# A four-stage graph network on one core: the last edge stage reordered, and a residual add of the second edge stage moved from VectorE into TensorE's accumulation

## The chip, the cores and the metric

The kernel runs on one core of a Trainium2 chip. The metric is the device time of one execution in microseconds (us). The kernel before takes 3179.11 us (median of 3 runs, 3176.0 to 3180.42). Engines are named as in the profile: PE is the matrix engine (PEld its weight loads), DVE the vector engine, ACT the scalar engine, POOL the engine that also issues the indirect gathers and scatters, SP the engine that issues the plain DMAs.

## The reference

Node features `x` (50000 x 128) pass four graph layers over 25000 edges (`src`, `dst` sorted); each layer's result is added to `x` and layer-normalised. Only rows that are the destination of an edge get a message; all other rows get a constant one. The two layers that the change touches:

```python
# layer 1 (second edge stage): message per edge, summed by destination, two output products, residual, norm
mid = concat(w * xs[src], ...)             # from x @ W_up, radial weights w and unit vectors
out = segment_sum(mid, dst) @ W_out        # (scalars and vectors)
x = layernorm(x + out)

# layer 3 (last stage): edge MLP, gated sum by destination, GRU cell, residual, norm
h = relu(layernorm(concat(x[src], x[dst], attr) @ W1 + b1) * ln_g + ln_b)
agg = segment_sum((h @ W2 + b2) * sigmoid(attr @ gate_w), dst)
r = sigmoid(agg @ Wi_r + bi_r + x @ Wh_r + bh_r)
z = sigmoid(agg @ Wi_z + bi_z + x @ Wh_z + bh_z)
n = tanh(agg @ Wi_n + bi_n + r * (x @ Wh_n + bh_n))
x = layernorm(x + (1 - z) * n + z * x)
```

## The kernel before

The kernel has five stages, one behind the other: all nodes once (as if no edge ended there), and then one stage for each layer over the edges, which are cut into 49 groups of 512 (four tiles of 128 edges). The stages lie at about 30 to 1000 us (nodes), 1000 to 1636 (edge stage 0), 1636 to 2024 (edge stage 1), 2024 to 2396 (edge stage 2) and 2396 to 3168 (edge stage 3, the last). Every engine has its own instruction stream. `pipeline(engine, step, groups, lag)` writes a stage as a loop of steps: in step t, `at(k, stage)` runs `stage` for group t-k. So the order of the `at` calls is the order in which an engine works, k says how many steps behind an operation runs, and an engine that waits inside a step holds up all that is written behind it. Buffers come in pairs (u = group mod 2); `reuse` makes a writer wait for the last reader of group g-2. PSUM banks are `ps[u][0]` to `ps[u][3]`.

**Edge stage 1**, group g. POOL gathers four tiles of source rows (`gather_src`, L837) and, later in its step, computes a reciprocal root (`rsqrt`, L775 and L777) and `s1_redirect` (L883). PE transposes the rows (`s1_tr`) into bank 0, ACT copies them out, PE multiplies them by `wup` (`s1_up`) into bank 1. DVE makes messages of it (`s1_messages`, L1873 to L1899). PE sums them by destination within a tile (`sum_runs`, L1248), DVE carries sums over tile borders (`carry`, L1779), PE multiplies by the two halves of `wo` (`s1_h`, L1313, L1314) into bank 1, DVE adds the rows of x loaded to `bC` (`s1_y`, L1905, into `bA2`) and takes the moments of `bA2` (`statistics` L1610, `aggregate` L1619), POOL takes the root, DVE the shift (L1840), ACT writes the normalised rows (`x_of`, L979), and SP stores them (L631). In a DVE step the messages of group t-1, `s1_y` of t-2 and then `carry` of t-1 stand one behind the other, so DVE waits in `carry` for the product that PE makes of the messages of the same step.

**Last stage**, group g. POOL gathers four tiles (`gather_src`), takes two roots (`rsqrt` for the group four steps back and for that two steps back) and scatters four tiles of results (`scatter`, L867), one behind the other. PE's step is: `s3_h` for t-2 (L1395 to L1397: edge MLP), `s3_gates` for t-3 (L1407 to L1416: gate products of `sums` a and of the transposed x, and a short product of nine rows for each bias), `s3_trs` and `s3_tr` for t-1 (transposes into banks 0 and 1), `s3_tr4` for t-3 (L1143 on `bE2`: the result back to rows), and `sum_runs` for t-2 (L1248). DVE and ACT between them run the chain of the gates for t-3: tanh for r (L1111), a bias pass for n's hidden part (L1113), `s3_rh` (L2027), tanh for z (L1117), `s3_ya` (L2031), `s3_ni` (L2036), tanh for n (L1122), `s3_yb` (L2040), `s3_yt` (L2046); and for t-2 the norm of h: `moments` (L1610, L1619), `scaled_by` (L1645), `s3_y` (L1652), `s3_relu` (L1102, L1105) and `carry` (L1779). The sigmoids are written as tanh of the half argument, and the result as twice its value, which the last norm takes out again (its epsilon is four times larger).

Of the kernel before, what the change touches and what calls it, by code (L numbers as in the profile page):

```python
# [27 lines left out]
ALU = mybir.AluOpType  # L28
# [5 lines left out]
G = 4  # L34
# [24 lines left out]
SCALED = 31  # L59
# [14 lines left out]
def build(nc, A, O):  # L74
    with ExitStack() as ctx:
# [110 lines left out]
        brz = sb("brz", [D, 3])  # L186

# [215 lines left out]
        def reuse_dma(eng, sem, u, use, each=16, stand=False):  # L403
# [5 lines left out]
            else:  # L409
# [25 lines left out]
               for k in range(4)]  # L435
# [5 lines left out]
        s1 = signals("redirect=gelu tr xt up rh m0b m1 vr vr01 vr012 m2 h_mm y st1 mv1 var1 rs1 shift x", E)  # L441
# [4 lines left out]
                                       "r_tanh z_tanh hn rh ni n ya yb yt tr4 st2 mv2 var2 rs2 shift x", E)  # L446
# [48 lines left out]
        def _(sp):  # L495
# [194 lines left out]
            pipeline(sp, s1_step, EDGE_GROUPS, 3, -2)  # L690
# [57 lines left out]
        def _(pool):  # L748
# [93 lines left out]
            def gather_src(k, table_, free):  # L842

                def stage(g, u, use):
                    apart(pool, *segd[k]["idx_in"][u](16 * (use + 1)))
                    reuse(pool, free, g, stand=True)
                    if k == 1:
                        reuse(pool, s1["redirect"], g, stand=True)
                    gather(table_, bW if k == 1 else bA, 0, segd[k]["src_in"], u)
                return stage  # L850
# [39 lines left out]
            pipeline(pool, s1_step, EDGE_GROUPS, 3, -1)  # L890
# [26 lines left out]
        def _(act):  # L917
# [163 lines left out]
            pipeline(act, s1_step, EDGE_GROUPS, 3)  # L1081
# [56 lines left out]
        def _(pe):  # L1138
# [161 lines left out]
            def s1_tr(g, u, use):  # L1300
                pe.wait_ge(*segd[1]["src_in"][u](16 * G * (use + 1)))
                reuse(pe, s1["xt"], g)
                transposes(ps[u][0], wide[u]).then_inc(s1["tr"].sem, 1)

            def s1_up(g, u, use):
                pe.wait_ge(*s1["xt"](g + 1))
                reuse(pe, s1["y"], g)
                rows_by(ps[u][1], xt[u], wup[:, :]).then_inc(s1["up"].sem, 1)

            def s1_h(g, u, use):  # L1310
                pe.wait_ge(*seg[1]["sums"](SUMS[1] * (g + 1)))
                for j in range(G):
                    pe.matmul(ps[u][1][:, j, :], sums[0][u][:, j, :], wo[0][:, :], start=True, stop=False)  # L1313
# [3 lines left out]
            def s1_step(at):  # L1317
                at(2, s1_h)
# [4 lines left out]
            pipeline(pe, s1_step, EDGE_GROUPS, 2)  # L1323
# [54 lines left out]
            def s3_tr(g, u, use):  # L1378
# [4 lines left out]
                reuse(pe, s3["r_tanh"], g)  # L1383
# [39 lines left out]
            def s3_step(at):  # L1423
# [12 lines left out]
        def _(dve):  # L1436
# [102 lines left out]
            scaled(dve.tensor_tensor(brz[:, :], bih[:, :], bhh[:, :], ALU.add))  # L1539
# [596 lines left out]
```

## Time and profile before

| | us |
|---|---|
| median of 3 runs | 3179.11 |
| profiled execution | 3169.55 |
| its span, first to last instruction | 3167.8 |
| PE busy | 2498.7 (79%) |
| DVE busy | 2445.7 (77%) |
| POOL busy | 2456.0 (78%) |
| ACT busy | 1624.0 (51%) |
| mean granted clock of PE, share of full speed | 0.891 |

The profile is of one execution. Busy times are over the whole span and add up stages with different limits; what holds one stage up is read from the order of its instructions over one step. The granted clock has two levels, 2.4 GHz (1.0) and 1.2 GHz (0.5); a share between them is a mean over a stretch. A line's bracket says how long the engine sat idle before it and what ended that.

### The profile page before, as it was taken

The page shows a single profiled execution, that of the slowest core. Times are in us where ns is not written, and L with a number is a line of the kernel's source. Part 1 is how long each engine was busy: PE and PEld are TensorE (multiplying, and loading weights), DVE is VectorE, ACT ScalarE, POOL GpSimd, SP SyncE. Part 2 cuts the span into 40 slices and gives each one's busy share as a digit, 9 for nine tenths or more (in the row PEclk, how much of TensorE's full clock was granted, in tenths as well). Part 3 has the DMA queues.
Part 4 walks back from the last instruction along what each step waited for, and adds up shares of the span by engine and source line. Part 5 has one row for each costly group of instructions (what it writes and reads, how often), then busy time and mean ns, then how long its engine had stood idle before and what let it go on. Part 6 is the DMA issues. An engine that isn't in the chain of part 4 may idle for free.

```text
span 3167.8 us, 65443 instructions
## 1 busy us (share of the span) xinstructions
PE 2498.7 (79%) x13118; PEld 1748.3 (55%) x13118; DVE 2445.7 (77%) x9774; ACT 1624.0 (51%) x3588; POOL 2456.0 (78%) x2712
## 2 busy tenths in 40 slices
PE   3899989989987666666657777677775999999996
PEld 2666666666664444444437666555554565655653
DVE  6999999999996877787759999677774666666664
ACT  2877777777775444444432233244442444444443
POOL 8999999999996777777767777588884676777764
PEclk9999999999997655655659999899996999999998
DMA  4444444444444666666647777556663233333331
GB/s 112 150 150 158 150 147 161 150 147 159 151 147 139 174 174 182 180 178 182 181 143 195 195 196 197 145 160 167 165 164 84 75 84 85 84 93 84 92 86 38
DMA packets 461507, 451.82 MB, mean 143 GB/s; under 512 B 141083, under 2 KB 317584, under 8 KB 461455
## 3 DMA queue, kind: packets, MB, share of 16 engines
q1 hardware_dynamic: 414605, 366.94, 38.1%
q0 software_dynamic: 43968, 83.05, 10.5%
q10 hardware_dynamic: 2882, 1.28, 0.2%
q14 instruction: 37, 0.30, 0.0%
q8 instruction: 15, 0.25, 0.0%
HBM read 243.70 MB, written 214.95 MB: 145 GB/s over the span
## 4 chain that ended last, share of the span: by engine, by line
POOL 12%; issue 11%; PE 10%; DVE 10%; ACT 3%; DMA 2%; DVEq 1%; POOLq 1%; SPq 0%; ACTq 0%
POOL bA L837 6%; PE ps L1248 4%; DVE sums L1779 3%; POOL rstd L785 2%; ACT bF L979 2%; POOL rstd L777 1%; POOL out L867 1%; PE ps L1143 1%; POOL bW L837 1%; DVE bE L1652 1%; DVE stats L1610 1%; DVE ps L2040 1%; DVE bE L2046 1%; ACT gn L1122 1%; ACT bE L1105 1%
## 5 line engine op out<-in xcount | busy, mean ns | idle before, releaser
L837 POOL DMA_INDIRECT bA<-x_table,idx x392 | 379.6, 968 | 134.6 <-issue 108.8
L1779 DVE SCALAR_TENSOR_TENSOR sums<-mask,sums,ps 128x128 f32<-128x128 bf16 x980 | 309.7, 345 | 162.4 <-PE ps L1248 145.8
L988 ACT ACTIVATE square<-ps 128x512 f32<-128x512 f32 x294 | 177.5, 604 | 304.4 <-PE ps L1275 179.9
L867 POOL DMA_INDIRECT out<-bF,scat x196 | 196.1, 1000 | 143.4 <-ACT bF L979 98.6
L785 POOL TENSOR_TENSOR rstd<-mv,neg_half 128x4 f32<-128x4 f32 x245 | 260.6, 1064 | 27.1 <-DVE mv L1627 23.9
L1073 ACT COPY xt<-ps 128x512 f32<-128x512 f32 x196 | 114.0, 582 | 306.9 <-PE ps L1143 277.6
L777 POOL TENSOR_TENSOR rstd<-vv,neg_half 128x4 f32<-128x4 f32 x245 | 250.3, 1022 | 20.4
L837 POOL DMA_INDIRECT bW<-x_table,idx x196 | 192.7, 983 | 92.9 <-issue 46.7
L867 POOL DMA_INDIRECT x_table<-bW,scat x196 | 199.7, 1019 | 67.3 <-issue 57.3
L837 POOL DMA_INDIRECT bA<-in_x,idx x196 | 189.4, 966 | 60.0 <-issue 57.5
L1248 PE MATMUL ps<-bS,bA 128*128 128x128 f32 x784 | 144.3, 341 | 90.6 <-DMA bA<-x_table,idx 48.2
L1184 PE MATMUL ps<-center,bG 128*128 128x128 f32 x784 | 159.1, 285 | 71.4 <-DVE bG L1689 65.8
L1610 DVE BATCH_NORM_STATS2 stats<-bA 128x6 f32<-128x128 f32 x980 | 210.4, 277 | 3.5
L1111 ACT ACTIVATE gr<-ps,brz 128x512 f32<-128x512 f32 x49 | 33.7, 687 | 340.7 <-PE ps L1409 340.7
L1627 DVE TENSOR_REDUCE mv<-square 128x4 f32<-128x516 f32 (+1 forms) x294 | 197.6, 672 | 9.9 <-ACT square L988 9.9
L1248 PEld LDWEIGHTS ps<-bS,bA 128*128 128x128 f32 x784 | 125.1, 242 | 139.8 <-issue 105.5
L1149 PEld LDWEIGHTS ps<-center,gel 128*128 128x128 f32 x1176 | 147.3, 197 | 77.1 <-ACT gel L994 76.6
L1619 DVE BATCH_NORM_AGGREGATE mv<-stats 128x2 f32<-128x6 f32 x1764 | 166.1, 157 | 27.4
L1273 PE MATMUL ps<-bias,ones 3*128 3x512 bf16 x98 | 57.9, 591 | 153.0 <-DVE sums L1779 150.9
L1149 PE MATMUL ps<-center,gel 128*128 128x128 f32 x1176 | 170.3, 289 | 1.6 <-ACT gel L994 1.6
L1184 PEld LDWEIGHTS ps<-center,bG 128*128 128x128 f32 x784 | 118.8, 191 | 88.5 <-DVE bG L1689 87.3
L807 POOL TENSOR_TENSOR rstd<-vv,neg_half 128x8 f32<-128x8 f32 x98 | 161.1, 1644 | 8.2
(321 smaller groups left out, 7840.5 us busy)
## 6 DMA issues: line engine op xcount, KB each, us to landing
x_table<-bF SPq DMA_DIRECT2D x196, 256.0 KB, 2.0
x_table<-bW SPq DMA_DIRECT2D x98, 264.0 KB, 2.3
bA<-in_x SPq DMA_DIRECT2D x98, 256.0 KB
x_table<-bD SPq DMA_DIRECT2D x98, 256.0 KB, 2.4
out<-bO SPq DMA_DIRECT2D x98, 256.0 KB
mask<-goes_on_line SPq DMA_DIRECT2D x196, 128.0 KB
bS<-same_run SPq DMA_DIRECT2D x98, 256.0 KB
bC<-x_table SPq DMA_DIRECT2D x98, 256.0 KB
```

What stands on the lines that cost most here:

```text
L777: pool.tensor_tensor(rstd[n][u][:, 0, :], vv[n][u][:, 0, :], neg_half[:, 0:G], ALU.pow).then_inc(s[f"rs{m}"].sem, 1)
L785: pool.tensor_tensor(rstd[n][u][:, 0, :], values(n, u), neg_half[:, 0:G], ALU.pow).then_inc(s[f"rs{m}"].sem, 1)
L837: pool.indirect_dma_start(out=buf[u][:, j, :], out_offset=None, in_=table_, in_offset=bass.IndirectOffsetOnAxis(ap=idx[u][:, col + j:col + ...
L867: pool.indirect_dma_start(out=table_, out_offset=bass.IndirectOffsetOnAxis(ap=scat[u][:, j:j + 1], axis=0), in_=buf[u][:, j, :], in_offset ...
L988: act.activation(target[u][:, :, 0:D], ps[u][source][:, :, :], ACT.Square, scale=scale).then_inc(done.sem, 1)
L1149: last = pe.matmul(target[:, j, :], source_t[:, j, :], weights, start=start, stop=stop)
L1184: pe.matmul(ps[u][3][:, j, :], bG[u][:, j, :], center[:, :], start=True, stop=False)
L1248: last = pe.matmul(ps[u][bank][:, j, :], messages[u][:, j, h * D:(h + 1) * D], bS[u][:, j, :], start=True, stop=True)
L1610: last = dve.bn_stats(stats[n][u][:, j, :], source[u][:, j, :])
L1619: last = dve.bn_aggr(mv[n][u][:, j, :], stats[n][u][:, j, :])
L1627: dve.tensor_reduce(mv[n][u][:, :, 1], squares[u][:, :, 0:width], mybir.AxisListType.X, ALU.add).then_inc(s[f"mv{m}"].sem, 1)
L1779: dve.scalar_tensor_tensor(sums[h][u][:, j, :], mask[u][:, j, :], before, ps[u][b][:, j, :], ALU.mult, ALU.add).then_inc(s["sums"].sem, 1)
```

## The change

Edge stage 1: the rows of x are added by PE, as a product with the identity that starts `s1_h`'s accumulation; `s1_y` and its buffer go, the moments and `x_of` read the PSUM bank; `s1_up` writes bank 0; `carry` runs one step behind the messages and all behind it one step later (lag 4); SP loads the radial weights a step earlier. Last stage: real sigmoids with a whole bias (`brz_full`) in place of tanh, n's hidden bias added within `s3_rh` and the ACT pass for it dropped; the three short bias products come first in `s3_gates`, then r, n's two parts, z; the wait for y stands ahead of all of them; in `s3_tr` the four short products come ahead of the four long ones; `sum_runs` comes ahead of `s3_tr4`; n ahead of z on ACT and `s3_ni` ahead of `s3_ya` on DVE; POOL's fourth gather comes behind the two roots. The core of the diff:

```diff
 # edge stage 1: SP, POOL, ACT
-                reuse(sp, s1["y"], g)
+                reuse(sp, s1["h_mm"], g)                       # s1_x_load
-                at(0, s1_w_load)
                 at(1, s1_x_load)
-                at(3, edge_store(s1["x"], x2_table, s1d["x_st"]))
+                at(-1, s1_w_load)
+                at(4, edge_store(s1["x"], x2_table, s1d["x_st"]))
-                at(3, rsqrt(0, s1, 1, 1.0, LN_EPS))
+                at(4, rsqrt(0, s1, 1, 1.0, LN_EPS))
-                at(3, x_of(0, s1, 1, 1, bF, bA2, s1d["x_st"]))
+                at(4, x_of(0, s1, 1, 1, bF, [ps[u][1] for u in range(U)], s1d["x_st"]))
 # PE
-                reuse(pe, s1["xt"], g)
+                reuse(pe, s1["m2"], g)                         # s1_tr
-                reuse(pe, s1["y"], g)
-                rows_by(ps[u][1], xt[u], wup[:, :]).then_inc(s1["up"].sem, 1)
+                rows_by(ps[u][0], xt[u], wup[:, :]).then_inc(s1["up"].sem, 1)
             def s1_h(g, u, use):
                 pe.wait_ge(*seg[1]["sums"](SUMS[1] * (g + 1)))
+                pe.wait_ge(*s1d["x_in"][u](16 * (use + 1)))
+                reuse(pe, s1["x"], g)
                 for j in range(G):
-                    pe.matmul(ps[u][1][:, j, :], sums[0][u][:, j, :], wo[0][:, :], start=True, stop=False)
+                    pe.matmul(ps[u][1][:, j, :], ident[:, :], bC[u][:, j, :], start=True, stop=False)
+                    pe.matmul(ps[u][1][:, j, :], sums[0][u][:, j, :], wo[0][:, :], start=False, stop=False)
                     last = pe.matmul(ps[u][1][:, j, :], sums[1][u][:, j, :], wo[1][:, :], start=False, stop=True)
-                at(2, s1_h)
+                at(3, s1_h)
 # DVE
                 at(1, s1_messages)
-                at(2, s1_y)
-                at(2, statistics(0, bA2, s1, 1, s1["y"]))
-                at(3, shift(0, s1, 1))
-                at(2, aggregate(0, s1, 1))
-                at(1, carry(1, [2, 3], s1["h_mm"]))
+                at(2, carry(1, [2, 3], s1["h_mm"]))
+                at(4, shift(0, s1, 1))
+                at(3, statistics(0, bank(1), s1, 1, s1["h_mm"]))
+                at(3, aggregate(0, s1, 1))
 # last stage: POOL
-                at(0, gather_src(3, x3_table, s3["trs"]))
-                at(4, rsqrt(1, s3, 2, 1.0, 4.0 * LN_EPS))
+                at(0, gather_src(3, x3_table, s3["trs"], range(0, G - 1)))
+                at(4, rsqrt(1, s3, 2, 1.0, LN_EPS))
                 at(2, rsqrt(0, s3, 1, 1.0, LN_EPS))
+                at(0, gather_src(3, x3_table, s3["trs"], range(G - 1, G)))
                 at(4, scatter(3, out, bF, s3["x"]))
 # ACT
-                act.activation(flat(gr[u]), flat(ps[u][1]), ACT.Tanh, bias=brz[:, 0:1], scale=0.5)
-                act.wait_ge(*s3["n_mm"](g + 1))
-                act.activation(flat(ps[u][0]), flat(ps[u][0]), ACT.Identity, bias=bhh[:, 2:3])
+                act.activation(flat(gr[u]), flat(ps[u][1]), ACT.Sigmoid, bias=brz_full[:, 0:1])
-                act.activation(flat(ps[u][2]), flat(ps[u][2]), ACT.Tanh, bias=brz[:, 1:2], scale=0.5)
+                act.activation(flat(ps[u][2]), flat(ps[u][2]), ACT.Sigmoid, bias=brz_full[:, 1:2])
                 at(3, s3_gates)
                 at(4, x_of(1, s3, 2, 3, bF, [ps[u][3] for u in range(U)], None))
+                at(3, s3_n)
                 at(3, s3_z)
                 at(2, s3_relu)
-                at(3, s3_n)
 # PE: s3_tr, s3_gates, order of the step
                 for j in range(G):
-                    pe.matmul(ps[u][1][:, j, :], bC[u][:, j, :], bS[u][:, j, :], start=True, stop=False)
-                    last = pe.matmul(ps[u][1][:, j, :], tail[u][:, j, :], in_tail[u][:, tile_edges(j)], start=False, stop=True)
+                    pe.matmul(ps[u][1][:, j, :], tail[u][:, j, :], in_tail[u][:, tile_edges(j)], start=j == 0, stop=False)
+                for j in range(G):
+                    last = pe.matmul(ps[u][1][:, j, :], bC[u][:, j, :], bS[u][:, j, :], start=False, stop=j == G - 1)
+                pe.wait_ge(*s3d["gs_in"][u](16 * (use + 1)))
+                pe.wait_ge(*s3["y"](g + 1))
                 pe.wait_ge(*seg[3]["sums"](SUMS[3] * (g + 1)))
-                pe.matmul(flat(ps[u][1]), wih[:, 0:D], a, start=True, stop=False)
+                for n, bank_ in enumerate((1, 2, 3)):
+                    pe.matmul(flat(ps[u][bank_]), b2ih9[:, n, :], gs, start=True, stop=False)
                 pe.matmul(flat(ps[u][1]), whh[:, 0:D], x, start=False, stop=False)
-                pe.matmul(flat(ps[u][1]), b2ih9[:, 0, :], gs, start=False, stop=True).then_inc(s3["r_mm"].sem, 1)
+                pe.matmul(flat(ps[u][1]), wih[:, 0:D], a, start=False, stop=True).then_inc(s3["r_mm"].sem, 1)
                 pe.matmul(flat(ps[u][0]), whh[:, 2 * D:3 * D], x, start=True, stop=True).then_inc(s3["n_mm"].sem, 1)
...
+                at(2, sum_runs(3, bE, [3], s3["relu"], s3["x"]))
                 at(3, s3_tr4)
-                at(2, sum_runs(3, bE, [3], s3["relu"], s3["x"]))
 # DVE: s3_rh, order of the step
-                dve.scalar_tensor_tensor(flat(bG[u]), flat(gr[u]), 1.0, flat(ps[u][0]), ALU.add, ALU.mult)
+                dve.scalar_tensor_tensor(flat(bG[u]), flat(ps[u][0]), bhh[:, 2:3], flat(gr[u]), ALU.add, ALU.mult)
...
                 at(2, s3_y)
+                at(3, s3_ni)
                 at(3, s3_ya)
-                at(3, s3_ni)
```

## Rows read from the trace of the kernel before

**Rows 1.** Windows by stage (length, busy us of PE, PEld, DVE, ACT, POOL, clock, DMA)
```profile
1636.00:2024.00 388.00, 272.35 (x2156) 250.85 (x2156) 328.63 (x1277) 109.42 (x245) 267.31 (x345) 0.96 0.69 184
2396.00:3168.00 772.00, 691.74 (x3290) 431.34 (x3290) 487.03 (x1831) 319.24 (x735) 507.37 (x590) 0.93 0.30 81
```

**Rows 2.** Timeline of POOL, edge stage 1 (start, length, engine, line, operation)
```profile
1682.03 1.07 POOL L837 DMA_INDIRECT bW<-x_table,idx  x1 [1.44 <-DMA idx<-in_edge_idx]
...
1696.37 1.07 POOL L837 DMA_INDIRECT bW<-x_table,idx  x1 [0.79 <-POOL src_all L883]
...
1992.14 1.07 POOL L837 DMA_INDIRECT bW<-x_table,idx  x1 [0.82 <-POOL src_all L883]
```

**Rows 3.** Timeline, DVE's lines of two steps, edge stage 1
```profile
1800.54 2.16 DVE L1779 SCALAR_TENSOR_TENSOR sums<-mask,sums,ps 128x128 f32<-128x128 bf16 x8 [0.53 <-PE ps L1248]
...
1807.64 2.15 DVE L1779 SCALAR_TENSOR_TENSOR sums<-mask,sums,ps 128x128 f32<-128x128 bf16 x8 [0.42 <-PE ps L1248]
...
1812.68 0.68 DVE L1905 TENSOR_TENSOR bA<-ps,bC 128x512 f32<-128x512 f32 x1
...
1815.28 2.16 DVE L1779 SCALAR_TENSOR_TENSOR sums<-mask,sums,ps 128x128 f32<-128x128 bf16 x8 [0.53 <-PE ps L1248]
```

**Rows 4.** One line's instructions, last stage (count, least, median, most ns, first and last start)
```profile
L2027 DVE SCALAR_TENSOR_TENSOR bG<-gr,ps x49: 686/689/690, 2442.4 to 3142.3; 128x512 f32<-128x512 f32 x49
```

**Rows 5.** Timeline of POOL, last stage
```profile
2808.37 1.08 POOL L867 DMA_INDIRECT out<-bF,scat  x1 [1.47 <-ACT bF L979]
...
2813.59 1.01 POOL L837 DMA_INDIRECT bA<-x_table,idx  x1 [0.30 <-issue]
...
2817.42 0.94 POOL L837 DMA_INDIRECT bA<-x_table,idx  x1 [0.31 <-DVE mv L1619]
2818.40 0.21 POOL L775 TENSOR_SCALAR vv<-mv 128x4 f32<-128x4 f32 x1
...
2820.10 1.01 POOL L777 TENSOR_TENSOR rstd<-vv,neg_half 128x4 f32<-128x4 f32 x1
2822.57 1.08 POOL L867 DMA_INDIRECT out<-bF,scat  x1 [1.46 <-ACT bF L979]
...
2838.24 1.08 POOL L867 DMA_INDIRECT out<-bF,scat  x1 [2.87 <-ACT bF L979]
```

**Rows 6.** Timeline of the same step, last stage: PE, ACT and DVE
```profile
2812.13 0.65 PE L1143 MATMUL ps<-ident,bE 128*128 128x128 f32 x4 [0.83 <-DVE bE L2046]
...
2812.62 1.08 PE L1248 MATMUL ps<-bS,bE 128*128 128x128 f32 x8
...
2813.54 0.39 PE L1395 MATMUL ps<-w1a,xt 128*128 128x128 f32 x2
...
2816.22 1.02 PE L1407 MATMUL ps<-sums,wih 128*128 128x512 f32 x2
...
2818.04 0.39 PE L1409 MATMUL ps<-gsum,b2ih 9*128 9x512 bf16 x1
...
2818.35 1.12 PE L1410 MATMUL ps<-xt,whh 128*128 128x512 f32 x2
2818.54 0.69 ACT L1111 ACTIVATE gr<-ps,brz 128x512 f32<-128x512 f32 x1 [6.62 <-PE ps L1409]
...
2819.51 0.66 ACT L1113 ACTIVATE ps<-ps,bhh 128x512 f32<-128x512 f32 x1 [0.29 <-PE ps L1410]
...
2821.31 1.13 DVE L1652 SCALAR_TENSOR_TENSOR bE<-ps,rstd,row_ln_b 128x128 f32<-128x128 f32 x4 [0.33 <-POOL rstd L777]
...
2822.78 1.28 ACT L1105 ACTIVATE bE<-bE,gate_t 128x128 f32<-128x128 f32 x4
```

**Rows 7.** The alternating products of `s3_tr`, timeline of PE
```profile
2823.78 0.49 PE L1385 MATMUL ps<-bS,bC 128*128 128x128 f32 x2
...
2824.36 0.49 PE L1385 MATMUL ps<-bS,bC 128*128 128x128 f32 x2
```

**Rows 8.** Table loads of ACT, groups by line (count, busy us, mean ns)
```profile
L1050 ACT ACT_TABLE_LOAD x26 | 33.4, 1283 | 0.1
```

More of the change, by code:

```diff
@@ L58 @@
 assert EARLY == U and EARLY * EDGE_GROUPS == NODE_GROUPS
-SCALED = 31
+SCALED = 32
 SUMS = (G, 2 * G, G, G)
@@ L186, in build @@
         brz = sb("brz", [D, 3])
+        brz_full = sb("brz_full", [D, 3])
         m0 = sb("m0", [2 * NB, 2 * H1])
@@ L840, in gather, with gather_src @@
                     ).then_inc(done[u].sem, 16)
-            def gather_src(k, table_, free):
+            def gather_src(k, table_, free, tiles=range(G)):
                 def stage(g, u, use):
[L845 to L849, printed above, removed]
+                    if tiles[0] == 0:
+                        apart(pool, *segd[k]["idx_in"][u](16 * (use + 1)))
+                        reuse(pool, free, g, stand=True)
+                        if k == 1:
+                            reuse(pool, s1["redirect"], g, stand=True)
+                    gather(table_, bW if k == 1 else bA, 0, segd[k]["src_in"], u, tiles)
                 return stage
@@ L886, in s1_step @@
                 at(-1, gather_src(1, x1_table, s1["tr"]))
[L887 removed]
+                at(4, rsqrt(0, s1, 1, 1.0, LN_EPS))
                 at(0, s1_redirect)
[L890 removed]
+            pipeline(pool, s1_step, EDGE_GROUPS, 4, -1)
             slots_done(pool, 1)
@@ L1110, in s3_gates @@
                 reuse(act, s3["rh"], g)
-                act.activation(flat(gr[u]), flat(ps[u][1]), ACT.Tanh, bias=brz[:, 0:1], scale=0.5).then_inc(s3["r_tanh"].sem, 1)
-                act.wait_ge(*s3["n_mm"](g + 1))
-                act.activation(flat(ps[u][0]), flat(ps[u][0]), ACT.Identity, bias=bhh[:, 2:3]).then_inc(s3["hn"].sem, 1)
+                act.activation(flat(gr[u]), flat(ps[u][1]), ACT.Sigmoid, bias=brz_full[:, 0:1]).then_inc(s3["r_gate"].sem, 1)
             def s3_z(g, u, use):
                 act.wait_ge(*s3["z_mm"](g + 1))
-                act.activation(flat(ps[u][2]), flat(ps[u][2]), ACT.Tanh, bias=brz[:, 1:2], scale=0.5).then_inc(s3["z_tanh"].sem, 1)
+                act.activation(flat(ps[u][2]), flat(ps[u][2]), ACT.Sigmoid, bias=brz_full[:, 1:2]).then_inc(s3["z_gate"].sem, 1)
             def s3_n(g, u, use):
@@ L1321, in s1_step @@
                 at(0, s1_up)
-            pipeline(pe, s1_step, EDGE_GROUPS, 2)
+            pipeline(pe, s1_step, EDGE_GROUPS, 3)
             slots_done(pe, 1)
@@ L1539, in _ @@
             scaled(dve.tensor_tensor(brz[:, :], bih[:, :], bhh[:, :], ALU.add))
+            scaled(dve.tensor_tensor(brz_full[:, :], bih[:, :], bhh[:, :], ALU.add))
             scaled(dve.tensor_scalar(wup[:, :], wup[:, :], s_up, None, ALU.mult))
@@ L1873, in s1_messages @@
                 dve.tensor_copy(rh[u][:, :, :], rhat[:, tiles_of(g), :]).then_inc(s1["rh"].sem, 1)
-                wv, up, md = bB[u], ps[u][1], mid[u]
+                wv, up, md = bB[u], ps[u][0], mid[u]
                 unit = rh[u][:, :, :].unsqueeze(3).broadcast_to((P, G, 3, MUL))
@@ L1899, in s1_messages @@
                 dve.tensor_tensor(md[:, :, MUL:2 * MUL], wv[:, :, 3 * MUL:4 * MUL], rq[u][:, :, :], ALU.mult).then_inc(s1["m2"].sem, 1)
-            def s1_y(g, u, use):
-                dve.wait_ge(*s1["h_mm"](g + 1))
-                dve.wait_ge(*s1d["x_in"][u](16 * (use + 1)))
-                reuse(dve, s1["x"], g)
-                dve.tensor_tensor(bA2[u][:, :, :], ps[u][1][:, :, :], bC[u][:, :, :], ALU.add).then_inc(s1["y"].sem, 1)
             def s1_step(at):
                 at(1, s1_messages)
-                at(2, s1_y)
-                at(2, statistics(0, bA2, s1, 1, s1["y"]))
-                at(3, shift(0, s1, 1))
-                at(2, aggregate(0, s1, 1))
-                at(1, carry(1, [2, 3], s1["h_mm"]))
-            pipeline(dve, s1_step, EDGE_GROUPS, 3)
+                at(2, carry(1, [2, 3], s1["h_mm"]))
+                at(4, shift(0, s1, 1))
+                at(3, statistics(0, bank(1), s1, 1, s1["h_mm"]))
+                at(3, aggregate(0, s1, 1))
+            pipeline(dve, s1_step, EDGE_GROUPS, 4)
             dve.wait_ge(*su["g_in"](16))
@@ L2024, in s3_rh @@
             def s3_rh(g, u, use):
-                dve.wait_ge(*s3["r_tanh"](g + 1))
-                dve.wait_ge(*s3["hn"](g + 1))
-                dve.scalar_tensor_tensor(flat(bG[u]), flat(gr[u]), 1.0, flat(ps[u][0]), ALU.add, ALU.mult).then_inc(s3["rh"].sem, 1)
+                dve.wait_ge(*s3["r_gate"](g + 1))
+                dve.wait_ge(*s3["n_mm"](g + 1))
+                dve.scalar_tensor_tensor(flat(bG[u]), flat(ps[u][0]), bhh[:, 2:3], flat(gr[u]), ALU.add, ALU.mult).then_inc(s3["rh"].sem, 1)
             def s3_ya(g, u, use):
-                dve.wait_ge(*s3["z_tanh"](g + 1))
-                dve.scalar_tensor_tensor(flat(bD[u]), flat(ps[u][2]), 3.0, flat(xt3[u]), ALU.add, ALU.mult).then_inc(s3["ya"].sem, 1)
+                dve.wait_ge(*s3["z_gate"](g + 1))
+                dve.scalar_tensor_tensor(flat(bD[u]), flat(ps[u][2]), 1.0, flat(xt3[u]), ALU.add, ALU.mult).then_inc(s3["ya"].sem, 1)
             def s3_ni(g, u, use):
@@ L2035, in s3_ni @@
                 dve.wait_ge(*s3["in_mm"](g + 1))
-                dve.scalar_tensor_tensor(flat(ps[u][3]), flat(bG[u]), 0.5, flat(ps[u][3]), ALU.mult, ALU.add).then_inc(s3["ni"].sem, 1)
+                dve.tensor_tensor(flat(ps[u][3]), flat(bG[u]), flat(ps[u][3]), ALU.add).then_inc(s3["ni"].sem, 1)
             def s3_yb(g, u, use):
```

18 lines of the change are left out of this document (7 added, 11 removed).

## The prediction

> **What bounds the kernel now.** I read the busy table by stage first, then, inside the two stages that the change touches, one step of each engine's timeline, and last the idle times in the brackets. Shares of busy time decide nothing here; what counts is the length of a step and which engine goes through it without a wait.
>
> Edge stage 1 takes 388 us for 49 groups [rows 1]. POOL's first gather of a group gives the pace: from the seventh group (1682.03) to the ninth (1696.37) two steps take 14.34, 7.17 us each, with nothing but fixed overheads between POOL's instructions; from there to the last (1992.14) forty steps take 295.77, 7.39 each [rows 2]. So POOL alone could do 7.17, and something slower holds it. That is DVE with PE: two DVE steps take 14.74 us, of which it waits 0.42 + 0.53 for PE's sums of the messages it has just made [rows 3]. The rest, 13.79, is 6.90 us of own work a step.
>
> The last stage takes 772 us [rows 1]. The 49 gate products on DVE lie between 2442.4 and 3142.3 [rows 4]: 48 steps of 14.58 us. Two loops close there. The first is POOL's: scatters 2808.37 to 2813.59 (5.22), gathers and the start of the roots to 2818.40 (4.81), two roots to 2821.11 (2.71), and then an idle 1.46 until ACT's rows are there; next scatter 2822.57, 14.20 in all [rows 5]. The second runs over all engines: `s3_tr4`, `sum_runs`, `s3_h`, `s3_gates`, r, n's bias pass, `s3_rh`, `s3_y`, relu, n, `s3_yb`, `s3_yt` and back to `s3_tr4` [rows 6]. It closes in the same step, with 0.33 before `s3_y` as a wait for POOL's root, so without POOL it would have about 13.9. The mean is 0.38 above 14.20 because in some steps PE falls to half clock: the step that follows takes 2838.24 - 2822.57 = 15.67, 1.47 longer [rows 5]; 0.38 / 1.47 is one step in four. The stage's mean granted clock is 0.93 [rows 1].
>
> **Edge stage 1, part by part.** `s1_y` goes: 0.68 us of DVE a step [rows 3]. `carry` one step behind the messages takes the two waits away (0.48 a step), since PE's sums are then a step old. DVE's own work becomes 6.90 - 0.68 = 6.2. PE gets four products with the identity: twelve products of that size take 16.22 - 13.54 = 2.68 [rows 6], so 0.9 more on 272.35 / 49 = 5.6 [rows 1], 6.5 in all. Both are below POOL's 7.17, so POOL ends the step and most of the gain on DVE is hidden. New waits: `s1_h` now waits for `x_of` two groups back, with the transposes, `sum_runs` and `s1_up` queued behind it on PE; it is covered by the 0.7 that PE has left in 7.17, and beyond that it would cost one for one. `s1_tr` waits for messages two groups back, a step old by then. SP's radial load moves a step earlier behind a wait on messages; mask, rows and store behind it are wanted a step or more later. Moments from PSUM, and ACT's pass from PSUM, are taken at nothing: the trace has the same two operations on PSUM in the last stage. Sum: 7.39 - 7.17 = 0.22 on 40 steps, -9 us (bounds 0, if POOL's pace late in the stage is its own, and -9), and +1 for the longer drain (one more step of lag, but the same chain for the last group): **-8**.
>
> **Last stage, the all-engine loop.** Counted from the start of `s3_tr4`, T:
> - `s3_tr4` 0.49 (12.13 to 12.62), then `s3_h` 2.68: T+3.17. `sum_runs` no longer stands between them; its 0.92 (12.62 to 13.54) comes at the end of the loop instead. No gain by itself.
> - Three short bias products: 0.31 each (18.04 to 18.35), 0.93; they were one ahead of r before, so +0.62 on this path. Alone, one costs 0.31 with a change of type on both sides; three in a row may cost less. I take 0.31 (bounds 0 and 0.31 each). T+4.10.
> - r's two products, 1.82 / 2 = 0.91 each (16.22 to 18.04): n's hidden product starts at T+5.92, and who reads it starts 1.16 later (18.35 to 19.51): T+7.08. r itself (0.69) is done by T+6.9. The bias pass on ACT (0.66 and a handover of 0.12) is gone from the path: `s3_rh` reads PSUM at once, with the bias as a scalar, at the same 0.69 [rows 4, 6].
> - `s3_rh` 0.69, `s3_y` 1.13, then `s3_ni` 0.69 in front of `s3_ya`, n 0.67, z 0.67 (each 512-column pass of ACT or DVE in rows 6 takes 0.66 to 0.69), the gate copy 0.2 (an estimate: relu starts 0.34 after `s3_y`'s end, 22.44 to 22.78, with copy and handover between), relu 1.28, `sum_runs` 0.92: 6.25. Handovers between engines, 0.1 each at three places: 0.3.
> - Next T: 7.08 + 6.25 + 0.3 = **13.6**. `s3_yb` and `s3_yt` (two passes, 1.4 from n's and z's end) run beside relu and are done at about 13.2, before `sum_runs` is.
>
> Every number of that list is from rows 6. `s3_tr` gets shorter: four alternations of 0.58 each (23.78 to 24.36) [rows 7], of which 0.22 is the long pair. That is up to 1.4 us less PE work, but it lies in the stretch in which PE waits for relu anyway (from about T+11 to T+12.6), so I count nothing; without that cover it would be worth its 1.4.
>
> **Last stage, POOL's loop.** The scatters keep 5.22, three gathers and the start of the first root take 3.83 (13.59 to 17.42) less 0.3 plus 0.02, about 3.55, two roots 2.71, the fourth gather 1.26 and a gap of 0.3: 13.0 [rows 5]. The 1.46 of idle is filled with the fourth gather; ACT's rows (ready about T+8.3) come before it ends, so no wait takes its place. The fourth gather moves past both roots: its rows are wanted by `s3_trs` a whole step later. So POOL needs 13.0 and the other loop 13.6; POOL's first root starts about T+4.5, the second ends near T+7.2, and `s3_y` wants it at T+7.8. SP waits for `sum_runs` and n's products as before; both come at the same place of the step or earlier.
>
> The gain undisturbed is 14.2 - 13.6 = 0.6, over 48 steps **-29 us**, with the half-clock steps left as frequent as they are. Bounds: 13.0 gives -58, 14.2 gives 0.
>
> **Tables and setup.** The Sigmoid needs its table once: a load takes 1.28 [rows 8], **+1**. The whole bias is one tiny DVE operation among the constants, under the loads: 0.
>
> **Sum.** -8 - 29 + 1 = -36 on the profiled 3169.55 (span 3167.8 and 1.75 around it). The runs shown have a median 9.6 above that execution; I carry the difference over: 3179.1 - 36 = **3143**.
>
> **The rivals.**
> *A, slower: the half clock spreads.* Each half-clock step costs 1.47 [rows 5]. In the last stage PE's idle stretch before `sum_runs` grows to about 1.6 us (before `s3_tr4` it was 0.83 [rows 6]). If every step then fell to half clock for a while, the step would be 13.6 + 1.47 = 15.07 against 14.58: +0.49 x 48 = +24, with edge stage 1 and the table 3179 + 17 = 3196. It turns slower from 0.98 / 1.47, two steps in three. Against it: the slow `s3_tr` is denser now, and edge stage 1 runs at 0.96 with PE busy for 272 of 388 us, the last stage at 0.93 with 692 of 772 [rows 1]. Chance 0.08.
> *B, slower: table switches.* If Sigmoid and Tanh did not share a table, two loads a step would lie on the chain (ahead of n and ahead of z): 2 x 1.28 = 2.57, a step of 16.5 with the half-clock share, +94 - 8: 3265. No row shows whether they share; edge stage 0 pays a load per switch, 26 on each of its two lines [rows 8], while tanh, relu, copies and scaled passes of the last stage run with none. Chance 0.04. The Trainium skill, page "ScalarE: Activation LUTs", section "Table sets: the hidden batching unit", warns to group calls by set, but lists tanh among the members of the sigmoid set; by that list the load comes once. No trace so far shows this pair, and the page's figure for a switch, about 2.7 us, would make rival B twice as dear.
> *C, faster: POOL's floor.* If the short products and handovers cost less than I count, the loop falls to POOL's 13.0: 48 x 1.2 = -58, with the rest 3114; without half-clock steps up to 18 less, 3096. Chance 0.13.
> *D, the last stage does not move:* the step stays at 14.2 because the second root reaches `s3_y` later than I place it, or ACT's order (relu behind z) costs what n's earlier place gives. Only edge stage 1 is left: 3171. Chance 0.14.
>
> **How the numbers follow.** The forecast (last stage 13.3 to 14.0 undisturbed, 3125 to 3165) has 0.61. The range reaches into C and D and leaves out A and B: 3100 to 3176. A measurement of this kernel can tell about 0.2% (6 us) from no change. Faster by more: the forecast, C and half of D, 0.81; within: half of D, 0.07; slower: A and B, 0.12.
>
> **What would show it.** In edge stage 1: POOL's gathers 7.2 apart with no wait on DVE, DVE no longer waiting for PE before `carry`, idle DVE time of about 1 us a step. In the last stage: gate products 13.6 apart in undisturbed steps, scatters behind the fourth gather without the 1.46 of idle, `s3_tr4` behind `sum_runs` with no wait for `s3_yt`, PE waiting for relu, no table load after the first. I am wrong if gathers stay 7.39 apart, if POOL waits for ACT's rows again, or if the granted clock of the last stage falls well below 0.93.

## The result, and the profile after

The changed kernel takes 3100.76 us (median of 4 runs, 3095.37 to 3104.01) where the kernel before, run beside it, takes 3177.9: a ratio of 0.9755, interval 0.9738 to 0.9772, or -77 us. The forecast was -36. The sign and the two stages were right, the size was not.

The profiled execution took 3095.37 us, its span is 3093.58, 74.2 less than before. Windows of the changed kernel: edge stage 1, the last stage, and a middle piece of the last stage (columns as in [rows 1]):

```profile
1636.00:2017.00 381.00, 301.09 (x2552) 290.27 (x2550) 301.27 (x1228) 102.30 (x245) 262.09 (x346) 0.97 0.66 189
2391.00:3094.00 703.00, 613.42 (x3290) 407.23 (x3290) 481.23 (x1831) 278.87 (x687) 510.41 (x590) 0.96 0.33 88
2500.00:3050.00 550.00, 508.79 (x2792) 340.31 (x2791) 399.96 (x1529) 235.41 (x583) 425.56 (x492) 1.00 0.36 94
```

The middle piece in the kernel before, same view:

```profile
2500.00:3050.00 550.00, 521.64 (x2529) 327.52 (x2529) 366.99 (x1382) 244.69 (x565) 387.07 (x450) 0.97 0.31 85
```

The granted clock of that piece rose from 0.97 to 1.00: the changed kernel has no half-clock step there, while the kernel before has twelve half-clock stretches between its third and its last step.

**Edge stage 1.** POOL's first gathers of four groups in the middle of the stage, changed kernel (timeline of POOL; to be read against [rows 2]):

```profile
1801.76 1.07 POOL L838 DMA_INDIRECT bW<-x_table,idx  x1 [0.82 <-POOL src_all L885]
...
1808.93 1.04 POOL L838 DMA_INDIRECT bW<-x_table,idx  x1 [0.79 <-POOL src_all L885]
...
1816.09 1.07 POOL L838 DMA_INDIRECT bW<-x_table,idx  x1 [0.81 <-POOL src_all L885]
...
1823.27 1.05 POOL L838 DMA_INDIRECT bW<-x_table,idx  x1 [0.79 <-POOL src_all L885]
```

Three steps take 21.51 us, 7.17 each: POOL's own pace, now kept to the end of the stage but for one longer step (8.99). From the ninth group's first gather to the last group's, forty steps take 289.08 us, where it was 295.77. DVE in these steps (timeline of DVE, against [rows 3]):

```profile
1805.50 2.16 DVE L1784 SCALAR_TENSOR_TENSOR sums<-mask,sums,ps 128x128 f32<-128x128 bf16 x8
1808.10 0.16 DVE L1845 SCALAR_TENSOR_TENSOR shifts<-mv,rstd 128x4 f32<-128x4 f32 x1 [0.45 <-POOL rstd L778]
...
1812.22 2.15 DVE L1784 SCALAR_TENSOR_TENSOR sums<-mask,sums,ps 128x128 f32<-128x128 bf16 x8
1815.24 0.16 DVE L1845 SCALAR_TENSOR_TENSOR shifts<-mv,rstd 128x4 f32<-128x4 f32 x1 [0.86 <-POOL rstd L778]
```

`carry` (the line with `sums`) no longer has a bracket: no wait for PE. DVE's two idle times are waits for POOL's root, 0.45 + 0.86 in two steps. The new wait of `s1_h` for `x_of` shows on PE as 46.6 us in 40 steps (waits of PE, 1700 to 1990 us: total, times, longest):

```profile
PE ps L1316 <- ACT bF L982: 46.6, 40, 2.9
```

That is 1.17 us a step, and the gathers stay 7.17 apart all the same.

**Last stage.** The gate product's line (one line's instructions, against [rows 4]):

```profile
L2025 DVE SCALAR_TENSOR_TENSOR bG<-ps,bhh,gr x49: 750/751/752, 2432.0 to 3068.9; 128x512 f32<-128x512 f32 x49
```

48 steps in 636.9 us, 13.27 each, where it was 14.58. They are even: the median is 13.26, and none is longer than that by 1 us or more. POOL in one step (timeline, against [rows 5]):

```profile
2805.23 1.02 POOL L869 DMA_INDIRECT out<-bF,scat  x1 [0.59 <-issue]
...
2810.43 0.99 POOL L838 DMA_INDIRECT bA<-x_table,idx  x1 [0.30 <-issue]
...
2814.01 0.19 POOL L776 TENSOR_SCALAR vv<-mv 128x4 f32<-128x4 f32 x1
...
2815.69 1.01 POOL L778 TENSOR_TENSOR rstd<-vv,neg_half 128x4 f32<-128x4 f32 x1
2816.88 1.07 POOL L838 DMA_INDIRECT bA<-x_table,idx  x1 [0.18 <-issue]
2818.48 1.02 POOL L869 DMA_INDIRECT out<-bF,scat  x1 [0.53 <-issue]
```

The fourth gather fills the old idle time before the scatters. What is left there is 0.53, against 0.30 between POOL's other transfers. ACT's rows (L982 in the next view) end at 2816.08 + 1.50 = 2817.58, and the scatter starts 0.90 later. In the kernel before the distance is the same, 2820.14 + 1.51 = 2821.65 to the scatter at 2822.57 [rows 5], by this line (timeline of ACT):

```profile
2820.14 1.51 ACT L979 ACTIVATE bF<-ps,shifts,rstd 128x128 f32<-128x128 f32 x4
```

So the scatter still follows ACT's rows. Between 2500 and 3050 us the distance is 0.86 to 1.02 in every step of every kernel below. The chain through PE, ACT and DVE in the same step and in the end of the one ahead (timeline, against [rows 6]):

```profile
2803.10 0.75 DVE L2025 SCALAR_TENSOR_TENSOR bG<-ps,bhh,gr 128x512 f32<-128x512 f32 x1 [0.63 <-PE ps L1417]
2803.77 1.12 DVE L1657 SCALAR_TENSOR_TENSOR bE<-ps,rstd,row_ln_b 128x128 f32<-128x128 f32 x4
2804.80 0.69 DVE L2034 TENSOR_TENSOR ps<-bG,ps 128x512 f32<-128x512 f32 x1
2805.52 0.69 ACT L1123 ACTIVATE gn<-ps,bih 128x512 f32<-128x512 f32 x1 [1.19 <-DVE ps L2034]
2806.10 0.65 ACT L1118 ACTIVATE ps<-ps,brz_full 128x512 f32<-128x512 f32 x1
2806.67 0.19 ACT L1105 COPY gate_t<-gates 128x4 f32 x1
2806.90 1.28 ACT L1108 ACTIVATE bE<-bE,gate_t 128x128 f32<-128x128 f32 x4
2808.30 1.15 PE L1249 MATMUL ps<-bS,bE 128*128 128x128 f32 x8 [0.89 <-ACT bE L1108]
2809.29 0.60 PE L1144 MATMUL ps<-ident,bE 128*128 128x128 f32 x4
2812.65 0.82 PE L1414 MATMUL ps<-gsum,b2ih 9*128 9x512 bf16 x3
2813.40 1.12 PE L1415 MATMUL ps<-xt,whh 128*128 128x512 f32 x2
2816.08 1.50 ACT L982 ACTIVATE bF<-ps,shifts,rstd 128x128 f32<-128x128 f32 x4
2816.36 0.75 DVE L2025 SCALAR_TENSOR_TENSOR bG<-ps,bhh,gr 128x512 f32<-128x512 f32 x1 [0.59 <-PE ps L1417]
```

From gate product to gate product 13.26 us, with PE's wait for relu (0.89) where the prediction put it. The only load on the gates' lines (groups by line):

```profile
L1114 ACT ACT_TABLE_LOAD x1 | 1.3, 1283 | 0.0
```

**Where the time went.** Edge stage 1: the first gather of the tails behind it starts 6.9 us earlier (2398.07 to 2391.20). Last stage: 699.9 - 636.9 = 62.9. Of these, (14.20 - 13.27) x 48 = 45 are the undisturbed step, and 0.38 x 48 = 18 the half-clock steps that are gone. The 14.20 is read from one step; with the mean step of b_trs_twice below, which has no half-clock stretch, 14.15, the two shares are 42 and 21. The other 4 or so lie ahead of the first gate product and in the drain. They aren't the change's to claim: the first gate product starts at 2432.0 here and at 2442.8 in a_tr_alternating, whose stages up to there are the same.

### The profile page after: what moved, and what is told of

Read it like the earlier page. It is cut to its first block and busy times, and to the rows that moved or that the text cites. A ratio compares the mean times of both kernels' runs of the same rounds, so it can differ in the third digit from the quotient of the medians.

```text
span 3093.6 us, 66093 instructions
## 1 busy us (share of the span) xinstructions
PE 2444.4 (79%) x13510; PEld 1760.7 (57%) x13510; DVE 2411.5 (78%) x9726; ACT 1575.0 (51%) x3540; POOL 2456.0 (79%) x2712
## 5 line engine op out<-in xcount | busy, mean ns | idle before, releaser
L982 ACT ACTIVATE bF<-ps,shifts,rstd 128x128 f32<-128x128 f32 x392 | 146.9, 458 | 91.4 <-DVE shifts L1845 91.4
L1114 ACT ACTIVATE gr<-ps,brz_full 128x512 f32<-128x512 f32 x49 | 33.7, 687 | 311.4 <-PE ps L1416 311.4
L1615 DVE BATCH_NORM_STATS2 stats<-bA 128x6 f32<-128x128 f32 x784 | 167.4, 276 | 1.8
```

The lines of the kernel that those rows point to most:

```text
L1615: last = dve.bn_stats(stats[n][u][:, j, :], source[u][:, j, :])
```

## The experiments

The experiments ran in three batches, each beside the kernel before (3178.61, 3170.37 and 3172.45 us), so the ratios are what compares. "Step" is the distance of gate products in the last stage, its median free of half-clock steps where those are few. "Stretches" are those at half clock in the trace between the third and the last step; the last step itself, in which several kernels have one more, the changed one too, is left out.

| kernel | us | ratio (interval) | mean step | median | stretches |
|---|---|---|---|---|---|
| before | | 1 | 14.58 | 14.30 | 12 |
| after | 3100.76 | 0.9755 (0.9738 to 0.9772) | 13.27 | 13.26 | 0 |
| a_stage1_before | 3108.07 | 0.9776 (0.976 to 0.9793) | 13.22 | 13.27 | 0 |
| a_tr_alternating | 3102.22 | 0.9760 (0.9744 to 0.9776) | 13.22 | 13.26 | 0 |
| a_tr4_first | 3138.99 | 0.9879 (0.9863 to 0.9896) | 13.94 | 13.76 | 3 |
| a_gathers_together | 3176.63 | 0.9998 (0.9988 to 1.0009) | 14.86 | 14.23 | 19 |
| b_fourth_gather | 3136.42 | 0.9896 (0.988 to 0.9913) | 13.94 | 13.90 | 0 |
| a_gathers_filler | 3141.03 | 0.9903 (0.9886 to 0.992) | 14.17 | 14.23 | 0 |
| a_hn_pass | 3137.29 | 0.9890 (0.987 to 0.9909) | 14.08 | 13.92 | 5 |
| a_z_first | 3139.14 | 0.9906 (0.9889 to 0.9922) | 14.06 | 13.92 | 0 |
| a_gate_copy_early | 3093.87 | 0.9748 (0.9734 to 0.9763) | 13.15 | 13.09 | 0 |
| a_gates_old | 3193.77 | 1.0056 (1.0033 to 1.0078) | 15.29 | 14.60 | 22 |
| b_tr_dense | 3171.84 | 0.9997 (0.9986 to 1.0007) | 14.58 | 14.30 | 12 |
| b_trs_twice | 3153.89 | 0.9943 (0.9925 to 0.9961) | 14.15 | 14.13 | 0 |

Names with a_ are the changed kernel with one part undone or altered, those with b_ the kernel before with one part alone.

**a_stage1_before**: the whole of edge stage 1 as before; of its edit, the core:

```diff
+                dve.tensor_tensor(bA2[u][:, :, :], ps[u][1][:, :, :], bC[u][:, :, :], ALU.add).then_inc(s1["y"].sem, 1)
...
-                    pe.matmul(ps[u][1][:, j, :], ident[:, :], bC[u][:, j, :], start=True, stop=False)
...
-                at(2, carry(1, [2, 3], s1["h_mm"]))
+                at(1, carry(1, [2, 3], s1["h_mm"]))
```

> The changed kernel with edge stage 1 as it was before (the add on VectorE, lag 3). Theory: stage 1 gave 7 us (gathers 7.17 instead of 7.39 apart), all else came from the last stage, so 3101 + 7 = 3108, last-stage step 13.27 and clock 1.00 there unchanged. Rival: the fuller PE of stage 1 also keeps the clock up later; then half-clock steps return in the last stage and it takes 3125.

3108.07, and 7.43 us a message step where the changed kernel has 7.16. The stage is worth 0.9776 - 0.9755, 6.7 us, and the median step of the last stage stays. The two intervals overlap, so the times alone do not separate this from nothing. The gathers do: their forty steps from the ninth group to the last take 288.9 to 290.0 us in all nine kernels with the new stage, and 295.6 to 296.7 in the five with the old one.

**a_tr_alternating**: `s3_tr` in its old order.

```diff
+                    pe.matmul(ps[u][1][:, j, :], bC[u][:, j, :], bS[u][:, j, :], start=True, stop=False)
+                    last = pe.matmul(ps[u][1][:, j, :], tail[u][:, j, :], in_tail[u][:, tile_edges(j)], start=False, stop=True)
```

> The changed kernel with the short and long products of s3_tr alternating again. Theory 1 (the alternation was what let PE fall to half clock): about one step in four is 1.5 us longer again, clock 0.97, 3101 + 18 = 3119. Theory 2 (it was tr4's place ahead of the sums): clock stays 1.00 and the extra PE time (1.0 us) hides in PE's wait for relu (1.1 to 1.3 us): 3101 to 3105.

No difference that the times show. PE's wait for relu shows where the 0.7 us a step lies (waits of PE in 2500 to 3050 us: total, times, longest). The changed kernel:

```profile
PE ps L1249 <- ACT bE L1108: 39.5, 40, 1.1
```

The same wait in a_tr_alternating:

```profile
PE ps L1249 <- ACT bE L1108: 12.0, 41, 0.4
```

The wait shrinks from 0.99 to 0.29 a time, and the step stays.

**a_tr4_first**: `s3_tr4` ahead of `sum_runs` again, on PE.

```diff
+                at(3, s3_tr4)
                 at(2, sum_runs(3, bE, [3], s3["relu"], s3["x"]))
-                at(3, s3_tr4)
```

> The changed kernel with s3_tr4 ahead of sum_runs again. Both theories: the loop gets longer, since PE waits for s3_yt and then still has the sums (0.92) before s3_h: about +0.65 a step, 13.9, +31: 3132. Theory 2 (this order let PE fall to half clock): 18 more, 3150, clock 0.97. Theory 1: 3132 and clock 1.00.

The median step is 0.50 longer, and a few half-clock steps are back.

**a_gathers_together**: all four gathers ahead of the roots again.

```diff
-                at(0, gather_src(3, x3_table, s3["trs"], range(0, G - 1)))
+                at(0, gather_src(3, x3_table, s3["trs"]))
...
-                at(0, gather_src(3, x3_table, s3["trs"], range(G - 1, G)))
```

> The changed kernel with all four gathers of the last stage ahead of the roots again. POOL theory (the scatter-gather-root-rows loop set 14.2 before): 5.2 + 4.84 + 1.33 + 0.4 + 1.5 + 0.9 = 14.2 a step, +0.9 x 48: 3144. All-engine theory (the loop over PE, ACT and DVE alone sets the step and POOL has slack): 13.3 a step, 3101.

The undisturbed step is 14.23, as POOL's order makes it, and the old idle time is back (timeline of POOL):

```profile
2806.40 1.01 POOL L778 TENSOR_TENSOR rstd<-vv,neg_half 128x4 f32<-128x4 f32 x1
2808.87 1.08 POOL L869 DMA_INDIRECT out<-bF,scat  x1 [1.47 <-ACT bF L981]
```

But the whole gain goes, not the part expected: 19 half-clock stretches, and the clock of the middle piece falls to 0.92 (windows):

```profile
2500.00:3050.00 550.00, 488.75 (x2462) 339.00 (x2462) 357.95 (x1360) 209.66 (x513) 378.57 (x440) 0.92 0.32 84
```

**b_fourth_gather**: in the kernel before, only the fourth gather moved behind the roots.

```diff
-                at(0, gather_src(3, x3_table, s3["trs"]))
+                at(0, gather_src(3, x3_table, s3["trs"], range(0, G - 1)))
...
+                at(0, gather_src(3, x3_table, s3["trs"], range(G - 1, G)))
```

> The kernel before with one edit alone: the fourth gather of the last stage behind the two roots. Theory (POOL's loop set the 14.2 and the all-engine loop needs about 13.9 without POOL): 0.3 a step less, -15, and -33 if the half-clock steps go as well: 3145 to 3164. Rival (this move alone is the key): most of the gain, under 3130.

One move on POOL gives 33 us. The undisturbed step falls only from about 14.15 to 13.90, 12 us in 48 steps; 13.9 is what the prediction gave the all-engine loop of before without POOL. The half-clock stretches, the other 21, are all gone, at a clock of 1.00 (windows):

```profile
2500.00:3050.00 550.00, 529.98 (x2661) 325.72 (x2660) 384.61 (x1464) 255.84 (x588) 410.71 (x476) 1.00 0.33 91
```

**a_gathers_filler**: as a_gathers_together, with `s3_tr`'s products done twice over.

```diff
+                for again_ in range(2):
                     for j in range(G):
                         pe.matmul(ps[u][1][:, j, :], tail[u][:, j, :], in_tail[u][:, tile_edges(j)], start=j == 0, stop=False)
...
```

> The changed kernel with the four gathers together, and PE doing the products of s3_tr twice (1.3 us more work in the stretch in which it waits for relu). Theory (with POOL at 14.2 a step PE idles longer, and that brings the half clock): clock back to 1.00, step 14.2, 3146. Rival (the half clock does not hang on PE's idle stretch): as without the filler, 3177.

More work on PE makes the kernel 30 us faster than a_gathers_together by the ratios. The undisturbed step is the same 14.23, but no step falls to half clock (windows):

```profile
2500.00:3050.00 550.00, 530.50 (x3047) 361.86 (x3046) 377.38 (x1437) 221.49 (x537) 398.89 (x465) 1.00 0.33 89
```

So POOL's order costs the step 0.97, 47 us in 48 steps, and the other 30 that a_gathers_together loses are the clock.

**a_hn_pass**: ACT's bias pass on n's hidden product back on the chain.

```diff
+                act.wait_ge(*s3["n_mm"](g + 1))
+                act.activation(flat(ps[u][0]), flat(ps[u][0]), ACT.Identity, bias=bhh[:, 2:3]).then_inc(s3["hn"].sem, 1)
...
+                dve.tensor_tensor(flat(bG[u]), flat(ps[u][0]), flat(gr[u]), ALU.mult).then_inc(s3["rh"].sem, 1)
```

> The changed kernel with the bias pass for n's hidden part on ACT again (0.66 and a handover ahead of s3_rh). All-engine loop theory: +0.75 a step, 14.0, 3137; with half-clock steps back up to 3155. Rival (POOL alone sets 13.27): under 3110.

The step's median is 0.66 longer, one pass of ACT, and five half-clock stretches are back.

**a_z_first**: z and relu ahead of n on ACT, `s3_ya` ahead of `s3_ni` on DVE.

```diff
-                at(3, s3_n)
                 at(3, s3_z)
                 at(2, s3_relu)
+                at(3, s3_n)
...
-                at(3, s3_ni)
                 at(3, s3_ya)
+                at(3, s3_ni)
```

> The changed kernel with the old order of the gates on ACT and DVE: z and relu ahead of n, s3_ya ahead of s3_ni. sum_runs comes 0.45 earlier, but s3_yt and with it s3_tr4 about 0.8 later: step 14.0, 3137. Rival (order does not matter, relu is what PE waits for): 13.0 to 13.3, 3090 to 3101.

Again 0.66, without a half-clock stretch.

**a_gates_old**: the old order of `s3_gates`, with n's input product last; of its edit, the core:

```diff
-                for n, bank_ in enumerate((1, 2, 3)):
-                    pe.matmul(flat(ps[u][bank_]), b2ih9[:, n, :], gs, start=True, stop=False)
...
+                pe.matmul(flat(ps[u][3]), wih[:, 2 * D:3 * D], a, start=True, stop=False)
+                pe.matmul(flat(ps[u][3]), b2ih9[:, 2, :], gs, start=False, stop=True).then_inc(s3["in_mm"].sem, 1)
```

> The changed kernel with the products of s3_gates in the order of before: r, its short bias product, n's hidden product, z with its bias, and last n's input product with its bias. Theory 1 (the new order pays by bringing n's input product forward): counted from s3_tr4, the hidden product is ready 0.5 to 0.6 earlier, but the input product only at about T+9.8 (3.17 + 2.13 + 0.91 + 2.13 + 1.22 and 0.25), where s3_ni starts at T+8.77 in the changed kernel; n, z, relu and the rest follow, so the step is 14.3, +1.05 x 48 = +50 us, ratio 0.991, and more if half-clock stretches come back. Theory 2 (what the new order costs in three bias products ahead of r is all that it does): the step is 0 to 0.5 shorter, 13.0 to 13.3, ratio 0.971 to 0.976.

Theory 1, and dearer: 14.60 and 22 half-clock stretches, slower than the kernel before. DVE now waits for that product (waits of DVE, 2500 to 3050 us), 1.58 a time:

```profile
DVE ps L2035 <- PE ps L1421: 55.4, 35, 1.6
```

**a_gate_copy_early**: the small copy of the gates ahead of r on ACT.

```diff
-                act.copy(gate_t[u][:, :], gates[:, tiles_of(g)]).then_inc(s3["gcol"].sem, 1)
...
+                at(2, s3_gcol)
                 at(3, s3_gates)
```

> The changed kernel with ScalarE's small copy of the four gates (0.20 us, just ahead of relu) issued before the tanh and sigmoid passes of the step, so that it is no longer between z and relu. Theory 1 (the step of 13.27 us in the changed kernel is the all-engine loop: z, gate copy, relu, sum_runs, s3_tr4, s3_h, r and back): the step falls by 0.23 (copy start to relu start, 2820.01 to 2820.24) to 13.04, which is also about the 13.0 that POOL's own loop needs; 48 steps give -11 us, ratio to before 0.972. Theory 2 (POOL's loop sets the step, 13.25 in the trace): the step stays at 13.27 and the ratio at 0.9755; POOL's gap of 0.53 ahead of the first scatter stays.

The median step falls by 0.17 of the 0.23, which the POOL theory has no place for, so it is the all-engine loop that sets 13.27. The ratio is the lowest of all, but its interval overlaps the changed kernel's: the gain of some 6 us that the steps show is not separated from none by the times.

**b_tr_dense** and **b_trs_twice**: the kernel before, with `s3_tr` in its new order, and with the transposes of `s3_trs` done twice.

```diff
+                    pe.matmul(ps[u][1][:, j, :], tail[u][:, j, :], in_tail[u][:, tile_edges(j)], start=j == 0, stop=False)
+                for j in range(G):
+                    last = pe.matmul(ps[u][1][:, j, :], bC[u][:, j, :], bS[u][:, j, :], start=False, stop=j == G - 1)
```

```diff
+                transposes(ps[u][0], bA[u])
                 transposes(ps[u][0], bA[u]).then_inc(s3["trs"].sem, 1)
```

> The kernel before with s3_tr alone changed: the four short products together and the eight long ones behind them, 1.4 us less TensorE work a step. Undisturbed steps stay at 14.2 in every theory, since POOL sets them. Theory 1 (half-clock stretches come from the time that TensorE waits in a step): its wait ahead of s3_tr4 grows from 0.75 to up to 2.1 us, the stretches become more (13 in before, 19 in the changed kernel with its gathers together), the step 14.7 to 14.9, +6 to +15 us, ratio 1.002 to 1.005. Theory 2 (they come from the alternation of short bf16 and long f32 products): they vanish, 14.2, -18 us, ratio 0.994.

> The kernel before with the four transposes of s3_trs done twice, 0.5 to 0.6 us more TensorE work a step, which leaves 0.2 of its 0.75 wait ahead of s3_tr4; the result is unchanged. Undisturbed steps stay at 14.2 (POOL). Theory 1 (half-clock stretches come from TensorE's waiting time): they vanish or become few, step 14.2 to 14.3, -14 to -18 us, ratio 0.994 to 0.996. Theory 2 (what TensorE does matters, and transposes don't count): 13 stretches remain, 14.58, ratio 1.000. Theory 3 (the wait wasn't spare): the step is 0.5 longer, +24 us, ratio 1.008.

The first misses in both theories: PE's wait grows from 0.75 (28.4 / 38) to 1.45 a step, and neither the step nor the twelve stretches change. Waits of PE, 2500 to 3050 us, in the kernel before:

```profile
PE ps L1143 <- DVE bE L2046: 28.4, 38, 1.0
```

In b_tr_dense:

```profile
PE ps L1143 <- DVE bE L2047: 53.6, 37, 1.7
```

The second comes out as its theory 1: the wait shrinks to 0.34 (13.4 / 39), every stretch is gone, and the time falls by 0.57%, 18 us; its step of 14.15 is about the 14.20 that I had read from one undisturbed step. That prices the half-clock steps of the kernel before by themselves: 18 us by the times, 21 by the mean steps ((14.58 - 14.15) x 48). Its wait, in the same view:

```profile
PE ps L1143 <- DVE bE L2047: 13.4, 39, 0.4
```

## Why the prediction was wrong, step by step

- **Edge stage 1, -8: right.** POOL ends the step at 7.17, DVE doesn't wait for PE any more, the stage is worth 6.7 to 7. DVE idles 0.65 a step rather than about 1.0. `s1_h`'s new wait is 1.17 a step, where the prediction gave PE 0.7 to cover it and charged the rest; POOL's pace shows no such charge.
- **POOL's loop, 13.0: right as a floor**, as far as the runs go: the lowest median step is 13.09 (a_gate_copy_early). The fourth gather goes into the idle time. The claim that ACT's rows come before it ends holds as well: `x_of` ends at 2817.58, the gather at 2817.95. That no wait takes the old one's place doesn't hold: the scatter starts 0.23 later than its 0.30 behind the gather would allow, 0.90 after the rows' end. `x_of` in turn starts as r's pass on ACT ends (2816.08), so POOL follows the other loop. The first root starts at T+4.72 (4.5 forecast), and the second is done before `s3_y` wants it.
- **The all-engine loop, 13.6: mis-sized.** It does set the step, but at 13.27; the term should have been 45 (42 with 14.15 as the old step), not 29. Its first half was right in sum, 7.07 against 7.08 up to the gate product, by two errors that cancel: `s3_h` takes 2.87 instead of 2.68, the three biases 0.75 instead of 0.93. The error is in the second half, 6.55 with the handovers, measured 6.19 (2803.10 to 2809.29). Start to start: `s3_rh` 0.67, `s3_y` 1.03, `s3_ni` 0.72, n 0.58, z 0.57, gate copy 0.23, relu 1.40, `sum_runs` 0.99. I billed `s3_rh`, `s3_y`, n and z at the full length of their rows, 0.31 too much, as the next instruction of an engine starts some 0.1 before the row of the one ahead ends. I billed the handovers on top, 0.3, where they and the rest show as 0.25.
- **"With the half-clock steps left as frequent as they are": wrong**, and the larger of the two errors: 18 us (21 by the steps of b_trs_twice). The prediction had the effect as a bound in rival C and as a loss in rival A, and let the forecast carry it unchanged. Moving the fourth gather alone takes all of them away, moving it back brings 19, and filling PE's wait removes them again at the same step.
- **Together:** -36 + 1 (edge stage 1) - 16 (loop) - 18 (clock) = -69; the trace has -74, the runs -77. The remainder is of the size by which the stages that the change doesn't touch vary between executions, and I don't assign it.
- **Each part of the last stage that was undone alone is needed**, but for `s3_tr`'s order. They lengthen the median step by 0.50 (`s3_tr4`), 0.66 (bias pass), 0.66 (n and z), 0.97 (gathers), 1.34 (products, with 22 half-clock stretches in that kernel); `s3_tr`'s order is worth 0, as forecast, behind PE's wait for relu. The sigmoids in place of tanh were not undone by themselves. The costs add up to more than the gain. The order of the chain suggests why, since n ahead of z is of little use while n's input product comes last, but no run undoes two parts at once.
- **Rivals.** A didn't come true: PE's wait before `sum_runs` is 0.99, not 1.6, with no half-clock step. Its mechanism is real all the same: it shows in a_gathers_together and a_gates_old, with 19 and 22 stretches. B is out: one load of 1283 ns on the Sigmoid's line, none per step. By the Trainium skill, page "ScalarE: Activation LUTs", section "Table sets: the hidden batching unit", sigmoid and tanh stand in one set; the trace agrees with its one load. That page of the Trainium skill has about 2.7 us for a switch, twice what these traces have: in edge stage 0 of the kernel before, 1.30 us lie between the end of the pass ahead of a load and the start of the pass behind it (1016.53 to 1017.83). C is nearest, with its 3096 without half-clock steps, though the loop ended above POOL's floor. D is out.
- **Smaller misses.** `s3_rh` was to stay at 0.69; with the bias as its scalar it takes 0.751. `s3_tr`'s new order was to take up to 1.4 us of PE's work out of a step; PE's wait grows by 0.70 in both kernels that differ in it alone (0.29 to 0.99, and 0.75 to 1.45). The table's +1 isn't on the path: the load ends at 2425.1, and the first r starts at 2431.1.

**What stays open.** Which property of a step lets the clock fall. A longer wait isn't enough by itself: before and b_tr_dense have the same twelve stretches at 0.75 and 1.45 of wait, the changed kernel none at 0.99. Nor does the wait in all decide: a_z_first waits about 1.5 a step, but in two pieces (0.99 for `s3_yt`, 0.46 for relu), and has none. Among kernels that wait about 1.6 a step in one piece, those with a median step of 13.8 to 13.9 have 3 and 5 stretches, that with 14.23 has 19, that with 14.60 has 22. There the stretches grow with the step, but no run changes the step's length alone, so that it is the cause is not shown.

## What to carry to other kernels

Where the record of the granted clock shows half-clock steps, they are a term of the sum and not a constant: ask for each edit whether the engine's waits get longer or shorter, and, as the wait alone didn't decide it here, give the forecast with them gone as well as with them kept. A chain is best summed from start to start of the same instructions in the trace, since rows overlap by about 0.1 us and a handover added to full rows is counted twice. And an engine that waits within its own loop (here POOL, with 1.46 ahead of the scatters) can be given one of its own later pieces of work to fill the wait, even if another loop then takes over the step.

## What the runs showed that was not expected

- Additional work can shorten a kernel: four transposes a step more in b_trs_twice, -18 us; eight products a step more in a_gathers_filler (twelve matmuls in the trace), 30 us less than without them. In both the undisturbed step stays about the same, and the granted clock goes to 1.00.
- Taking 0.7 us a step of TensorE's waiting away (a_tr_alternating), or adding as much to it (b_tr_dense), does nothing where the clock isn't touched.
- POOL's scatter starts 0.90 us after ACT's last row of its data is done (2817.58 to 2818.48), while two transfers in a row lie 0.30 apart. A wait that is nearly covered can so still cost some tenths.
